# Projecting, splitting, storing and loading queries and keys two steps ahead in a two-layer attention and expert kernel

### Which function is being tuned?

```python
xn = layernorm(x)
x = x + attn0(xn) + ffn0(xn)
xn = layernorm(x)
x = x + attn1(xn) + ffn1(xn)

def attn0(xn):                       # causal, scores clipped
    q, k, v = heads(xn @ Wqkv.T)
    s = clip(q @ k.T * SCALE, -10, 10) + causal_mask
    return (softmax(s) @ v) @ Wout.T

def ffn0(xt):                        # 8 experts, one per token, 512 slots each
    probs = softmax(xt @ wg); idx = argmax(probs)
    kept = (place of the token within its expert) < T // E
    return where(kept, probs[idx] * (xt @ W[idx].T + b[idx]), 0)

def attn1(x):                        # 38 backward offsets per query
    scores = q . k[n - offset] * scale + pos_bias[offset]   # -inf where n < offset
    flat = softmax(scores) . v[n - offset]
    return flat * sigmoid(x @ Wgate.T + bgate) @ Wout.T + bout

def ffn1(x):                         # top 2 of 8 experts, and a shared one
    top_w, top_i = top_k(x @ gate_w + gate_b, 2)
    out = sum(softmax(top_w)[j] * (gelu(x @ w1[e] + b1[e]) @ w2[e] + b2[e]) for j, e in top_i)
    return out + gelu(x @ ws1 + bs1) @ ws2 + bs2
```

### Which lines change?

- `spread` (the stores to scratch) and `load` run two steps ahead of the scores, no longer one. Turning, projecting, splitting and the moments of each engine are shifted by one step with them, and step 1 is prepared ahead of the first scores of its layer.
- The transposed tokens `xnT` have two buffers. The normalised tokens are written straight into `XN`, and the transfer from `xn` to `XN` (`keep`) is gone.
- The writes of `scr_line` and the loads of the two tables move from ahead of step 1's stores into the body of steps 1 and 2, and the splitting of the tables from steps 1 and 3 to steps 4 and 5.
- The spare slots: in layer 0 each step fills 512 rows of `x_slots` (1280 before), in layer 1 each step fills 768 rows; `y_slots0` loses its second half and its fills (512 rows a step), and a dropped token now gathers another row of the first half.

The diff, cut to its core:

```diff
-    y_slots0 = nc.dram_tensor("y_slots0", (2 * B * T, D), F32, kind="Internal").ap()
+    y_slots0 = nc.dram_tensor("y_slots0", (B * T, D), F32, kind="Internal").ap()
...
-        slots0_at = sb("slots0_at", [P, NT + ST], I32)
+        slots0_at = sb("slots0_at", [P, NT], I32)
+        slots0_from = sb("slots0_from", [P, NT + ST], I32)
...
-        xn = sb("xn", [P, ST, D])
-        xnT = sb("xnT", [P, SC])
+        xnT = [sb(f"xnT{u}", [P, SC]) for u in range(2)]
...
+        def normal_tile(step, t):
+
+            return XN[:, step % NS * ST + t, :]
...
-                    sp.dma_start(scr_x[at], xnT[:]).then_inc(xnT_kept, 16)
+                    sp.dma_start(scr_x[at], xnT[step % 2][:]).then_inc(xnT_kept, 16)
                 sp.wait_ge(scratch_in, 192 * (step + 1))
-
-            def keep(step):
-
-                at = step - NS * layer[0]
-                sp.wait_ge(xn_done, step + 1)
-                sp.dma_start(XN[:, at * ST:(at + 1) * ST, :], xn[:]).then_inc(xn_kept, 16)
...
-            keep(0)
             spread(0)
             load(0)
             sp.dma_start(X[:, 2 * ST:NT, :], x_tiles[:, 2 * ST:NT, :]).then_inc(x_rest, 16)
-            sp.wait_ge(lines_done, 1)
-            for a in range(2):
-                sp.dma_start(bass.AP(tensor=scr_line.tensor, offset=scr_line.offset + a * H * BLK * (LINE + 1),
-                                     ap=[[BLK * (LINE + 1), H], [LINE + 1, BLK], [1, LINE - 1]]),
-                             bass.AP(tensor=tables[:].tensor, offset=tables[:].offset + a * LINE,
-                                     ap=[[9 * TW // 2, H], [0, BLK], [1, LINE - 1]])).then_inc(lines_in, 16)
-            sp.wait_ge(lines_in, 32)
-            load_table(query_table, 1, query_table_in)
-            load_table(key_table, 0, key_table_in)
-
-            def fill_slots(s):
-
-                for dst, rows, done in ((x_slots, BLOCKS * SLOTS // NS, spare_in), (y_slots0[B * T:, :], B * T // NS, spare0_in)):
-                    sp.dma_start(dst[bass.ds(s * rows, rows), :].rearrange("(a p) d -> p a d", p=P),
-                                 spread_over(ones_sq, [[P, P], [0, rows // P], [1, D]])).then_inc(done, 16)
+            spread(1)
+            load(1)
+
+            def fill_slots(first, rows):
+
+                sp.dma_start(x_slots[first:first + rows, :].rearrange("(a p) d -> p a d", p=P),
+                             spread_over(ones_sq, [[P, P], [0, rows // P], [1, D]])).then_inc(spare_in, 16)
 
             sp.wait_ge(consts, 5)
-            fill_slots(0)
...
             def body(s, first, last):
-                if s + 1 < NS:
-                    keep(s + 1)
-                    spread(s + 1)
-                    load(s + 1)
-                    fill_slots(s + 1)
+                if s + 2 < NS:
+                    spread(s + 2)
+                fill_slots(s * CAP, CAP)
+                if s == 1:
+                    sp.wait_ge(lines_done, 1)
+                    for a in range(2):
+                        sp.dma_start(bass.AP(tensor=scr_line.tensor, offset=scr_line.offset + a * H * BLK * (LINE + 1),
+                                             ap=[[BLK * (LINE + 1), H], [LINE + 1, BLK], [1, LINE - 1]]),
+                                     bass.AP(tensor=tables[:].tensor, offset=tables[:].offset + a * LINE,
+                                             ap=[[9 * TW // 2, H], [0, BLK], [1, LINE - 1]])).then_inc(lines_in, 16)
+                if s == 2:
+                    sp.wait_ge(lines_in, 32)
+                    load_table(query_table, 1, query_table_in)
+                    load_table(key_table, 0, key_table_in)
+                if s + 2 < NS:
+                    load(s + 2)
             steps(body)
...
-            keep(NS)
             spread(NS)
             load(NS)
+            spread(NS + 1)
+            load(NS + 1)
             load_maxima(0)
 
             def body1(s, first, last):
                 n = 2 * s
-                if not last:
-                    keep(s + 1)
-                    spread(s + 1)
-                    load(s + 1)
+                if s + 2 < 2 * NS:
+                    spread(s + 2)
                 load_maxima(n + 1 - B)
+                rows = (BLOCKS * SLOTS - B * T) // NS
+                fill_slots(B * T + (s - NS) * rows, rows)
                 if not last:
                     load_maxima(n + 2 - B)
+                if s + 2 < 2 * NS:
+                    load(s + 2)
             steps(body1, NS)
...
             low(0)
             power(1)
+            low(1)
+            power(2)
...
-                if not last:
-                    low(s + 1)
                 if s + 2 < NS:
-                    power(s + 2)
-                if s in (1, 3):
-                    split_tables(s // 2)
+                    low(s + 2)
+                if s + 3 < NS:
+                    power(s + 3)
+                if s in (4, 5):
+                    split_tables(s - 4)
                 if last:
-                    pool.wait_ge(xn_kept, 16 * NS)
+                    pool.wait_ge(xn_done, NS)
                     pool.wait_ge(slots0_done, 1)
                     pool.wait_ge(spare_in, 16 * NS)
...
+            low(NS + 1)
+            power(NS + 2)
+            gather0(3)
...
-                    pool.wait_ge(xn_kept, 32 * NS)
+                    pool.wait_ge(xn_done, 2 * NS)
+                    pool.wait_ge(spare_in, 32 * NS)
...
-                if step:
-                    dve.wait_ge(xn_kept, 16 * step)
-                    dve.wait_ge(xn_turned, step)
                 for t in range(ST):
-                    last = dve.tensor_scalar(xn[:, t, :], tokens(step, t),
+                    last = dve.tensor_scalar(normal_tile(step, t), tokens(step, t),
...
             normalise(1)
+            split(1)
+            dve.wait_ge(x_rest, 32)
+            moments_of(2)
+            normalise(2)
...
+                dve.tensor_copy(slots0_from[:, 0:NT], rs[0][:])
                 dve.tensor_tensor(gate0[:], kept[:], rs[2][:], ALU.mult)
                 link(dve.tensor_scalar(rs[1][:], kept[:], -1.0, 1.0, ALU.mult, ALU.add))
                 link(dve.tensor_tensor(rs[1][:], rs[1][:], token[:], ALU.mult))
                 link(dve.tensor_tensor(rs[0][:], rs[0][:], rs[1][:], ALU.add))
-                dve.tensor_copy(slots0_at[:, 0:NT], rs[0][:]).then_inc(slots0_done, 1)
+                dve.tensor_copy(slots0_at[:], rs[0][:]).then_inc(slots0_done, 1)
...
-                if not last:
-                    split(s + 1)
+                if s + 2 < NS:
+                    split(s + 2)
                 clip(n, 4)
-                if s + 2 < NS:
-                    dve.wait_ge(x_rest, 32)
-                    moments_of(s + 2)
+                if s + 3 < NS:
+                    moments_of(s + 3)
                 clip(n + 1, 0)
                 if n:
                     add_out(n - 1)
@@ -835,8 +843,8 @@
                 if routes_now(s):
                     choose0()
                 clip(n + 1, 3)
-                if s + 2 < NS:
-                    normalise(s + 2)
+                if s + 3 < NS:
+                    normalise(s + 3)
...
+            split(NS + 1)
             for i in range(UNITS):
...
                     if ranks:
                         maxima(m, 2)
                     add_bias(n + u, 1)
-                    if u == 0 and not last:
-                        split(s + 1)
+                    if u == 0 and s + 2 < 2 * NS:
+                        split(s + 2)
                     if last and u == 0:
                         slots1()
                     if not (first and u == 0):
                         finish(1 - u, n + u - 1)
-                    if u and s + 2 < 2 * NS:
-                        stream(s + 2 - NS)
-                        moments_of(s + 2)
+                    if u and s + 3 < 2 * NS:
+                        stream(s + 3 - NS)
+                        moments_of(s + 3)
                     if ranks:
                         maxima(m, 3)
                     add_bias(n + u, 2)
-                    if u and s + 2 < 2 * NS:
-                        normalise(s + 2)
+                    if u and s + 3 < 2 * NS:
+                        normalise(s + 3)
                     if ranks:
                         maxima(m, 4)
                         negate(m)
...
-            def turn(step, first):
+            def turn(step):
                 act.wait_ge(xn_turned, step + 1)
-                if not first:
-                    act.wait_ge(v_ps, 2 * step)
-                    if step > NS:
-                        act.wait_ge(xnT_kept, 16 * (step - NS))
-                act.activation(xnT[:], psA[:], ACT.Copy).then_inc(xnT_done, 1)
+                if step >= 2:
+                    act.wait_ge(v_ps, 2 * (step - 1))
+                if step >= NS + 2:
+                    act.wait_ge(xnT_kept, 16 * (step - NS - 1))
+                act.activation(xnT[step % 2][:], psA[:], ACT.Copy).then_inc(xnT_done, 1)
...
```

(108 more changed lines are left out.)

### What did one profiled run look like?

One profiled execution on the slowest core, in us unless ns is written; L12 is line 12 of the kernel. 1 busy time (PEld: TensorE's weight loads), 2 busy tenths in 40 slices (PEclk: granted clock), 3 DMA queues, 4 the chain that ended last, 5 costly groups with the idle time before them and its releaser, 6 DMA issues.

```text
span 1269.6 us, 26687 instructions
## 1 busy us (share of the span) xinstructions
PE 870.1 (69%) x10898; PEld 646.8 (51%) x10898; DVE 584.4 (46%) x1287; ACT 332.7 (26%) x555; POOL 288.5 (23%) x278
## 2 busy tenths in 40 slices
PE   3514676776604467798788888798572299999990
PEld 2413554555404246565656565566451178888650
DVE  5413768667703243656464646554751022222242
ACT  2302333344201112222222222222120033333330
POOL 4100316111462200202020202000077400000575
PEclk8756878788856668888978897988887599999995
DMA  4985566665124504141423132323011266666332
GB/s 123 148 171 129 119 139 138 138 138 130 39 73 116 130 26 94 37 92 47 82 59 70 49 80 65 64 64 56 2 62 51 76 186 185 192 188 184 91 101 76
DMA packets 129907, 127.30 MB, mean 100 GB/s; under 512 B 12611, under 2 KB 113424, under 8 KB 126736
## 3 DMA queue, kind: packets, MB, share of 16 engines
q1 hardware_dynamic: 123664, 113.26, 37.6%
q0 software_dynamic: 6144, 12.60, 3.5%
HBM read 68.28 MB, written 52.94 MB: 95 GB/s over the span
## 4 chain that ended last, share of the span: by engine, by line
PE 27%; DMA 23%; SPq 16%; POOL 13%; DVE 12%; issue 9%; ACT 1%; POOLq 0%; DVEq 0%; ACTq 0%
DMA ks<-scr_k 12%; SPq L306 8%; PE psN L1454 7%; POOL x_slots L602 5%; POOL tables L623 5%; PE psS L1631 5%; DMA tables<-in_L_ffn_w 4%; PE psS L1624 3%; PE psN L1790 3%; DMA scr_k<-k_parts 3%; POOL x_slots L555 3%; PE psS L1417 3%; DMA scr_line<-tables 2%; SPq L329 2%; DVE wide_all L889 2%
## 5 line engine op out<-in xcount | busy, mean ns | idle before, releaser
L896 DVE TENSOR_REDUCE granules<-psS 128x16 f32<-128x1024 f32 x80 | 97.9, 1224 | 217.7 <-PE psS L1631 184.1
L1417 PE MATMUL psS<-qs,ks 48*64 48x256 bf16 (+7 forms) x2048 | 113.6, 251 | 110.5 <-DMA ks<-scr_k 97.0
L1417 PEld LDWEIGHTS psS<-qs,ks 48*64 48x64 bf16 (+1 forms) x2048 | 91.6, 116 | 139.8 <-DMA ks<-scr_k 84.4
L686 DVE SCALAR_TENSOR_TENSOR wide_all<-wide_all,cap 128x1024 f32<-128x1024 f32 x80 | 107.4, 1359 | 101.1 <-ACT wide_all L1200 100.8
L1454 PE MATMUL psN<-wide_all,vals 128*32 128x192 f32 (+3 forms) x2048 | 135.8, 342 | 8.7 <-DVE wide_all L686 8.7
L1200 ACT ACTIVATE wide_all<-psS 128x1024 f32<-128x1024 f32 x80 | 81.5, 1024 | 187.8 <-PE psS L1417 187.8
L1454 PE MATMUL psN<-wide_all,ones_pad 128*32 128x192 f32 (+3 forms) x2048 | 127.0, 331 | 0.0
L1624 PE MATMUL psS<-ks,qs 48*64 48x128 bf16 (+3 forms) x1024 | 61.9, 267 | 89.4 <-DVE granules L896 46.5
L1286 ACT ACTIVATE wide_all<-wide_all 128x1024 f32<-128x1024 f32 x48 | 50.7, 1057 | 269.1 <-DVE wide_all L889 269.1
L1624 PEld LDWEIGHTS psS<-ks,qs 48*64 48x64 bf16 x1024 | 49.8, 125 | 115.3 <-DVE granules L896 51.0
L623 POOL DMA_INDIRECT tables<-y_slots,slots_at x64 | 61.1, 955 | 200.6 <-DMA y_slots<-tables 181.4
(11 more groups left out here) (253 smaller groups left out, 1252.1 us busy)
## 6 DMA issues: line engine op xcount, KB each, us to landing
tables<-in_L_ffn_w SPq DMA_DIRECT2D x80, 256.0 KB, 3.1
qs<-scr_q SPq DMA_DIRECT2D x32, 384.0 KB, 5.7
ks<-scr_k SPq DMA_DIRECT2D x32, 384.0 KB, 9.2
scr_q<-q_parts SPq DMA_DIRECT2D x32, 192.0 KB, 2.8
scr_k<-k_parts SPq DMA_DIRECT2D x32, 192.0 KB, 2.8
x_slots<-ones_sq SPq DMA_DIRECT2D x8, 640.0 KB, 12.0
tables<-x_slots SPq DMA_DIRECT2D x40, 128.0 KB, 2.2
y_slots<-tables SPq DMA_DIRECT2D x40, 128.0 KB, 3.0
```

The lines of the kernel that those rows point to most:

```text
L686: dve.scalar_tensor_tensor(out=to, in0=to, scalar=CLIP_LO, in1=top, op0=ALU.max, op1=ALU.min).then_inc(clipped, 1)
L896: dve.tensor_reduce(out=granules[:, 16 * i:16 * (i + 1)], in_=psS[0][:].rearrange("p a (g c) -> p (a g) c", c=BLK), axis=AX.X, op=ALU.max) ...
L1417: last = pe.matmul(ps[r:r + BLK, w, at:at + width], kb[r:r + rows, p, t0 + BLK * b:t0 + BLK * (b + 1)], qb[r:r + rows, p, t0 + BLK * b:t0 ...
```

### What were the times without the change?

| | us |
|---|---|
| median of 3 runs | 1268.34 (1267.52 to 1269.44) |
| the profiled execution: its own time | 1271.36 |
| the profiled execution: its span | 1269.6 |

### Did it help?

Faster: a run takes 8.3% less time than it did.

The kernel after takes 1164.26 us (median of 4 runs, 1162.33 to 1165.17), the kernel before 1268.89 us in the runs of the same comparison: a ratio of 0.9168 (95% interval 0.9141 to 0.9194), 104.6 us less. The spans of the two profiled executions are 1163.4 and 1269.6 us. The page of the kernel after: busy time of each engine, then rows of the span in 40 slices, here of 29.1 us.

What follows compares the result with a forecast made beforehand. It took PE's waits for keys to bound both attention stages, with DVE the next limit in layer 0. Gains of 25 + 36 + 33 = 94 us took 1268 to 1174 us, range 1140 to 1212 us, 8 times in 10.

Steps and rivals of the forecast that it cites:

- The start, 25 us: Layer 0 before step 1: the 37.3 us key wait goes, longer DVE preparation takes part back; 25 us gained.
- Layer 0's steps 2 to 7, 36 us: Layer 0 attention: key waits vanish, DVE becomes the limit, steps of 34.5 us take 28.5; 36 us gained.
- Layer 1, 33 us: Layer 1 attention: 26.6 us of key waits go, 16.3 us stay, more full clock adds 6; 33 us gained.
- The end, 0 us: Expert stages: they stay as they are, with no term in the sum.
- The fills, 0 us: Fills of spare slots in the attention steps: fewer bytes gain nothing visible.
- The way to a slower kernel: Loads of steps 3 and 4 land late behind line writes, longer starts cancel gains: about 1275 us; slower, chance 0.04.

### Why was the prediction right, and where its terms were not?

The main cause of the measured 104.6 us is that the keys of a step are loaded a step earlier, so that PE hardly waits for them: the waits fell from 139.9 to 10.6 us, 3.9 us ahead of the first scores and 6.7 us ahead of the first maxima pass. With the early loads alone undone in the kernel after it took 1241.9 us, 77.6 us more, and 87.6 us of waits for keys stood in its trace. Every part of the change except working ahead gave 1258.3 us, so working ahead as a whole is 94.1 us, and 16.4 us of that come from preparing and storing earlier, without the early loads.

The prediction was a sum of 94 us, for 1174 us; measured were 104.6 us and 1164.3 us, inside its range of 1140 to 1212 us. Term by term:

- **The start, 25 us.** The step was: the 37.3 us wait before step 1 goes, and DVE's longer preparation takes 12 of them back. This term was too small: by sequence 1 the kernel is 42.4 us ahead, though its first sequence ends 8.0 us later (66.61 against 58.59 us). The stall of 9.00 us under the line writes in step 0 went as well, and the prediction had not counted it. Part of it came back two steps later, where the line writes run now: sequences 4 and 5 lose 6.8 us. Moved alone in the kernel before, the line writes gave 23.9 us; put back first in the kernel after, they cost 13.6 us.
- **Layer 0's steps 2 to 7, 36 us.** The step was: 34.5 us become 28.5, with DVE as the new limit. The limit was named rightly: DVE is busy for 57.4 of 60 us from 170 to 230 us, where the steps take 28.5 to 29.0 us. From sequence 1 to sequence 13 the lead grows by 29.2 us (71.6 less 42.4), which is 36 less the 6.8 us lost under the line writes.
- **Layer 1, 33 us.** This term was mis-sized most: 47.3 us. Two things were small in it. A full step gained 5.7 us, of which 3.8 us are the wait ((42.9 - 16.3) / 7) and some 2 us are PE doing the same 738 matmuls in 48.9 instead of 50.3 to 52.5 us, at a granted clock of 0.91 instead of 0.84 to 0.89. And the last step but one has no turn and projection any more: 46.2 instead of 63.5 us, at a clock of 1.00. It takes 46.3 us with the early loads undone too, so this part is owed to the earlier preparation and not to the keys. That work was not saved, it moved ahead of the first step, where PE had waited 16.3 us for its keys (the prediction let this wait stand; 6.7 us of it are left): from the first scatter of layer 0 to the first maxima pass it is 105.2 us (260.6 to 365.8), before 105.8 us (332.1 to 437.9). The Trainium skill, "TensorE: Matmul & The Clock Gate", section "Part 1: The HAM clock gate", says that the engine's default is the lower of two rates, 1.2 and 2.4 GHz, and that activity lifts it; the trace agrees, with 0.84 to 0.89 granted in steps with a wait for keys, and 0.88 in one and 0.91 in four full steps without.
- **The end, 0 us.** "The expert stages stay as they are" was the step that failed. The way from the last score to the end grew by 13.2 us, because the scatter into the slots waits for a last fill that SyncE issues only after it has waited for the maxima. With this fill issued ahead of that wait the kernel took 1148.4 us, 15.9 us less.
- **The fills, 0 us.** Right: with the large fills back in layer 0 and the last one out of the way the kernel took 1149.2 us, against 1148.4 us with small ones issued early.
- **The way to a slower kernel** had the loads late behind the line writes. The longest load of keys did take 24.6 us (9.7 us is the median), but with a step of slack no step behind the first of either layer waits for its keys any more.

The main mechanism was forecast rightly; that its time came within 10 us of the measured one is in part luck, as its errors partly cancelled: the start and layer 1 gave some 17 and 14 us more than forecast, the line writes under running steps took back 7 us and the end 13 us.

### What carries over to other kernels?

A chain of store, load and wait between steps is best priced in two parts: its wait in the rows, and the clock that the busy engine lost after it. Whether a look-ahead is used shows in when the load is issued; computing and storing earlier gave 16.4 us without it, and 94.1 us with it. Where one queue issues everything in order, look at what each transfer stands behind, the small ones with a late reader too: a fill behind an unrelated wait cost 16 us, while 640 KB of further fills in each step of layer 0, with slack, cost nothing that could be measured.

### What did the runs show of the hardware?

Under the line writes (2.5 MB, 28 us, 95 to 101 GB/s on the core's DMA engines) and the transfers queued behind them, PE stands in the middle of a group of matmuls, with "issue" as the only cause named: 9.00 us in the kernel before, 5.60 and 5.85 us after, 7.17 us in the kernel with everything but the look-ahead, 4.37 and 4.54 us with the line writes moved alone. Most of the gaps move with the line writes when these move; three, at 157.73 to 160.04 us in three of the traces, come after them, under other transfers (4.13 us in the kernel after, where the DMA engines are busy 98% from 140 to 170 us).

The traces tie these gaps to the fetch of instructions. In the eight traces 14 such gaps of more than 2 us stand (2.43 to 10.16 us), and in each a 16 KB packet on q8, a queue of instruction packets, ends within the gap, and PE goes on 1.2 to 1.7 us after it. In the kernel before, this packet runs from 65.99 to 66.93 us and PE goes on at 68.35 us; in the kernel after, the packets run from 111.10 to 111.98 us and from 125.05 to 126.43 us, and PE goes on at 113.61 and 128.05 us. The Trainium skill, "Runtime: NRT & Kernel Launch", section "Instruction fetch mechanics", says that each engine's sequencer fetches its instructions in blocks through a DMA queue of its own and that this is mostly hidden; the traces agree with the blocks and the queue, but these 14 fetches were not hidden. The packets themselves take only 0.9 to 1.6 us; that they start late because the DMA engines are busy with the line writes and what is queued behind them is argued from the times and not shown. No run took the line writes away.
